# A layer norm at the entry of four phases: who copies to bf16, how the chunks are split over the engines, and which queue parks X

**Profile.** The page is one execution under the profiler, slowest core; times in us unless marked ns, Lnnn a source line. Parts: engine busy times, 40 slices in busy tenths (PEclk is TensorE's granted clock), DMA queues, the critical chain, the costliest instruction groups (busy, mean ns, idle before and its releaser), DMA issues.

```text
span 10959.3 us, 88805 instructions; the slowest of 8 cores (10835.5 to 10959.3 us)
## 1 busy us (share of the span) xinstructions
PE 6038.9 (55%) x20128; PEld 1887.2 (17%) x20128; DVE 3199.6 (29%) x5889; ACT 2751.5 (25%) x3584; POOL 733.8 (7%) x888
## 2 busy tenths in 40 slices
PE   1167763557774567772444444444355666456674
PEld 0021211112221112220111111111111222112221
DVE  0130015442213432204333333333443221443122
ACT  0037651231101231102333333333123100132010
POOL 2100003110001100003000000001210000210000
PEclk9978886667776667775666666666677888668896
DMA  9800011014440004341000000001102344002444
GB/s 110 86 9 1 1 31 20 1 24 103 100 104 22 1 22 100 94 109 36 5 5 6 6 6 6 5 5 34 20 1 48 97 107 100 1 1 55 110 111 111
DMA packets 1045861, 496.24 MB, mean 45 GB/s; under 512 B 885824, under 2 KB 932160, under 8 KB 1044320
## 3 DMA queue, kind: packets, MB, share of 16 engines
q1 hardware_dynamic: 883264, 412.95, 15.3%
q0 software_dynamic: 134464, 52.44, 5.0%
q10 hardware_dynamic: 27648, 25.18, 0.8%
HBM read 504.84 MB, written 67.10 MB: 52 GB/s over the span
## 4 chain that ended last, share of the span: by engine, by line
PE 33%; DMA 19%; DVE 16%; ACT 14%; issue 10%; POOL 3%; DVEq 1%; another core or an unknown queue 1%; ACTq 1%; SPq 1%; POOLq 0%
DMA PT<-w2C 8%; DMA KD<-w1C 5%; PE SP L1300 5%; ACT PT L666 4%; DMA BC<-x 3%; PE PVa L1242 2%; PE PVb L1252 2%; ACT PT L1682 2%; ACT PT L1060 1%; PE PVa L1079 1%; PE SP L1242 1%; PE SP L1111 1%; DVE PT L1069 1%; PE SP L1252 1%; DMA TMPE<-TMPB 1%
## 5 line engine op out<-in xcount | busy, mean ns | idle before, releaser
L1300 PE MATMUL SP<-B,PT 128*128 128x512 bf16 (+1 forms) x2816 | 988.4, 493 | 527.9 <-DMA PT<-w2C 514.4
L861 PE MATMUL SP<-WSLOT,B 128*128 128x512 bf16 x1536 | 454.0, 462 | 457.9 <-DVE B L848 261.9
L666 ACT ACTIVATE PT<-SP 128x1024 bf16<-128x1024 f32 x512 | 523.8, 1023 | 302.9 <-PE SP L652 190.3
L1060 ACT ACTIVATE PT<-SP 128x1024 bf16<-128x1024 f32 x448 | 458.3, 1023 | 375.8 <-PE PVb L1086 200.8
L1300 PEld LDWEIGHTS SP<-B,PT 128*128 128x128 bf16 (+1 forms) x2816 | 269.7, 111 | 1257.4 <-issue 1191.0
L1313 DVE SCALAR_TENSOR_TENSOR X<-SP,B2C,X 128x512 f32<-128x512 f32 x128 | 96.2, 751 | 1216.9 <-PE SP L1300 1206.9
L1069 DVE TENSOR_TENSOR PT<-PT,MASKS 128x1024 bf16<-128x1024 bf16 x448 | 320.4, 715 | 348.3 <-ACT PT L1060 337.6
L1682 ACT ACTIVATE PT<-SP 128x1024 bf16<-128x1024 f32 x320 | 327.4, 1023 | 307.4 <-PE SP L1664 223.0
L545 DVE TENSOR_TENSOR AR<-PVa,TMP 64x512 bf16<-64x512 f32 x96 | 65.6, 683 | 1089.4 <-ACT TMP L541 1089.4
L1037 PE MATMUL SP<-B,AR 64*128 64x512 bf16 x448 | 221.7, 521 | 262.1 <-ACT PT L1060 173.5
L1260 ACT ACT_TABLE_LOAD x16 | 20.5, 1283 | 1354.3 <-PE SP L1252 1354.3
(11 more groups left out here) (267 smaller groups left out, 10925.2 us busy)
## 6 DMA issues: line engine op xcount, KB each, us to landing
KD<-w1C SPq DMA_DIRECT2D x672, 256.0 KB, 3.7
PT<-w2C SPq DMA_DIRECT2D x672, 256.0 KB, 2.6
w1C<-fw POOLq DMA_DIRECT2D x84, 256.0 KB, 25.4
xpark<-X ACTq DMA_DIRECT2D x64, 256.0 KB, 9.9
WSLOT<-wqkvC SPq DMA_DIRECT2D x4, 3072.0 KB, 11.3
BC<-xpark SPq DMA_DIRECT2D x44, 256.0 KB, 3.5
w2C<-fw POOLq DMA_DIRECT2D x42, 256.0 KB, 59.1
BC<-x SPq DMA_DIRECT2D x128, 64.0 KB, 8.0
```

Source lines behind the costliest of these rows:

```text
L666: se = sop(lambda e, sl=sl: e.activation(PT[:, 2 * sl:2 * sl + 2, :], SP[:, 1024 * sl:1024 * sl + 1024], AF.Exp), waits=wE)
L861: sh=sh, ring=ring: e.matmul(PB[bank][:, :], ZBr(c, ring, 1 + 128 * q + sh, 128), WSLOT[:, c, 512 * part:512 * (part + 1)], start=(c == 0) ...
L1060: se = sop(lambda e, sl=sl: e.activation(PT[:, 2 * sl:2 * sl + 2, :], SP[:, 1024 * sl:1024 * sl + 1024], AF.Exp, scale=8.0), waits=wE)
L1300: ot=ot, oi=oi: e.matmul(PB[oi][:, :], bass.AP(PT, 1024 * par + 128 * ot, [[4 * 512, wid], [1, 128]]), B[0:wid, 512 * pr:512 * (pr + 1)], ...
```

**Old kernel.**

| what | us |
|---|---|
| time before, median of 2 runs | 11021.36 (10963.52 to 11079.2) |
| the profiled execution, its time | 10960.88 |
| its span on the slowest core | 10959.3 |
| spans of the 8 cores | 10835.5 to 10959.3 |
| entry of attention A | about 492 to 600 |
| entry of the first FFN phase | about 1590 to 1700 |
| entry of attention B | about 4985 to 5120 |
| entry of the second FFN phase | about 7569 to 7700 |

**Task.**

```python
x = hidden_states                       # (8, 2048, 1024) f32
x = x + attn_a(layernorm(x), ...)       # 16 heads, one K/V head
x = x + ffn(layernorm(x), ...)          # two layers of local attention + MLP
x = x + attn_b(layernorm(x), ...)       # latent attention, causal
x = x + ffn(layernorm(x), ...)          # the same two layers again

def layernorm(x, eps=1e-5):
    m = mean(x, -1); v = var(x, -1)
    return (x - m) / sqrt(v + eps)
```

**Patch.**

`snap` now casts chunks 0 to 3 on ScalarE and chunks 4 to 7 on VectorE, for every caller; GpSimd casts none. In `mat` with gp=True VectorE has chunks 0 to 4 and GpSimd 5 to 7. The 32 DMAs that park X are issued by the sync queue, where ScalarE's queue issued them. The rest follows from these three: the waits that named chunk 4, and the projection of attention B that asks which engine wrote its chunk.

```diff
-        vchunks = range(0, 4 if gp else NCH)
-        gchunks = range(4, NCH) if gp else []
+        vchunks = range(0, 5 if gp else NCH)
+        gchunks = range(5, NCH) if gp else []
 
         def snap(tb):
             lo = 1 + 512 * tb
-            for c in vchunks:
+            for c in range(4):
+                s_snap[tb] = sop(lambda e, c=c, lo=lo: e.copy(
+                    Bs(c, lo, 512), Xs(c, lo, 512)),
+                    waits=[(S["s"], S["s"].n)])
+            for c in range(4, NCH):
                 v_snap[tb] = vop(lambda e, c=c, lo=lo: e.tensor_copy(
                     Bs(c, lo, 512), Xs(c, lo, 512)),
                     waits=[(S["v"], S["v"].n)])
-            for c in gchunks:
-                g_snap[tb] = gop(lambda e, c=c, lo=lo: e.tensor_copy(
-                    Bs(c, lo, 512), Xs(c, lo, 512)),
-                    waits=[(S["gc"], S["gc"].n)])
 
         def stats(tb):
             lo = 1 + 512 * tb
-            deps = [(S["v"], v_snap[tb])]
-            if gp:
-                deps.append((S["gc"], g_snap[tb]))
+            deps = [(S["v"], v_snap[tb]), (S["s"], s_snap[tb])]
...
-                        (w_extra if c == 4 else []))
+                        (w_extra if c == 5 else []))
...
-                d_park[tb] = dma("scalar", psem[tb],
+                d_park[tb] = dma("sync", psem[tb],
                                  xpark[c, :, lo:lo + 512],
                                  Xs(c, lo, 512),
...
-                        w0 += [(S["v"], v_mat[tb]) if hp < 4 else
+                        w0 += [(S["v"], v_mat[tb]) if hp < 5 else
                                (S["gc"], g_mat[tb])]
```

More of the change, by code:

```diff
@@ L425, in entry_ln @@
         v_snap = [0] * NTB
-        g_snap = [0] * NTB
+        s_snap = [0] * NTB
         v_mat = [0] * NTB
         g_mat = [0] * NTB
-        vchunks = range(0, 4 if gp else NCH)
-        gchunks = range(4, NCH) if gp else []
+        vchunks = range(0, 5 if gp else NCH)
+        gchunks = range(5, NCH) if gp else []
         def snap(tb):
             lo = 1 + 512 * tb
-            for c in vchunks:
+            for c in range(4):
[3 more added lines that the diff above has]
+            for c in range(4, NCH):
                 v_snap[tb] = vop(lambda e, c=c, lo=lo: e.tensor_copy(
@@ L485, in mat @@
                         waits=[(S["gc"], S["gc"].n), (S["v"], v_bc)] +
-                        (w_extra if c == 4 and hh == 0 else []))
+                        (w_extra if c == 5 and hh == 0 else []))
                     g_mat[tb] = gop(
```

**Estimate beforehand.** Four entries change: ScalarE's queue starts the FFN entries' chain, VectorE bounds their blocks, GpSimd's passes hold attention B. Gains 42 + 8 + 8 + 21 = 79 us from about 10965 give 10885; predicted 10890 us, range 10810 to 10990.

**After the run.** Faster: a run takes 0.75% less time than it did.

The kernel after took 10932.46 us (median of 29 runs, 10815.14 to 11025.08), the kernel before 11010.58 us (28 runs). The ratio is 0.9925, with a 95% interval of 0.9901 to 0.9949: 83 us faster (0.0075 x 11010.58), between 56 and 109. That is within 2%. Ratios leave out runs in which one half of the chip was disturbed.

What follows compares the result with a forecast made beforehand.

Steps and rivals of the forecast that it cites:

- The queue, forecast 42 us: Both FFN entries: with sync issuing the parking DMAs, first squares wait only some 3 us for copies; 42 us back together.
- the 18 of the forecast: Second FFN entry: 18 us back, where ScalarE's queue held the first square for 19.6 us.
- the 24: First FFN entry: 24 us back, where ScalarE's queue issued parking DMAs for 26.6 us before the first square.
- the parking of the first block lands in time: FFN entry: the first block's eight parking DMAs land by about 1603, before its normalizing starts near 1609.
- The opposite way: Fifth chunk costs 38 us over twelve blocks, parking gates first normalizing, queue returns nothing; near 11000 us; no separate chance given.
- Attention A, forecast 8 us: Attention A's entry: halving VectorE's 4.17 us of casts per block saves 8 us.
- Attention B, forecast 21 us: Attention B's entry: 16 us from GpSimd's shorter passes, 7 from its casts, less 2 at the end, leaving 21 us.
- forecast 5.4: Attention B: GpSimd's passes are 5.4 us shorter per block with one chunk less, 16 us over three blocks.
- forecast 7: Attention B's first block: no more waiting for GpSimd's casts behind its DMA issues, 7 us saved.
- forecast 2: Attention B's end: VectorE's extra chunk takes 2 us back.
- Blocks of the FFN entries, forecast 8 us in all: FFN blocks, bound by VectorE: GpSimd stops earlier, later passes run at 0.8 us instead of 1.5; 1 us saved a block.

Runs made afterwards that it cites:

- the two half-changes: The kernel before with only the 32 parking DMAs moved to sync, ratio 0.9981; the kernel after with these DMAs back on ScalarE's queue, ratio 1.0013.

**Why the prediction was right, and where a term was off.**

The forecast was 10890 us from a run of about 10965, a gain of 79 us or 0.7%, within 2%. Measured were 10932.46 against 11010.58 us, ratio 0.9925, about 83 us. The absolute time came out higher because the kernel before did: the forecast started from 10965, near the faster of two runs, and the median of 28 was 11010.58. The four entries lost 77.5 us. That this meets the forecast 79 so closely is partly luck, as two misses cancel: the queue gave 5 us more than forecast, and the blocks of the FFN entries 5 us less.

**The main cause** is that ScalarE's queue no longer issues the 32 DMAs that park X. In each FFN phase ScalarE has to square the first block before anything is normalized, and its queue issued DMAs for 26.62 us first (first FFN phase, core 6). With only these DMAs moved to sync, and nothing else of the change, the two FFN entries shrank by 26.6 and 20.1 us, 46.7 of the 77.5 us that the four entries lost. With everything else of the change but these DMAs left on ScalarE, the FFN entries became 6 and 5 us longer than before and the kernel was no faster than before (ratio 1.0013, 0.9991 to 1.0036).

**The queue, forecast 42 us: right in kind, 46.7 measured.** The step was: the queue's hold, less 3 us for the casts, comes back. In the first FFN phase it was read from one core, 26.6 us. The mean over the cores was 29.4, and the first square came 29.1 us into the entry before and 2.9 with only the parking moved. In the second phase the 19.6 us are those of a row of 28 DMAs, and less 3 they give 16.6, not the 18 of the forecast. The whole row, with the line that waits for it:

```profile
7567.50 21.90 ACTq L215 DMA_DIRECT2D xpark<-X  x32
...
7589.62 0.63 ACT L363 ACTIVATE TMPA<-B 128x512 bf16<-128x512 bf16 x1 [25.69 <-DMA xpark<-X]
```

So 18 was too small by 2 for the measured 20.1, and the 24 by nearly 3 for 26.6. The casts did cost some 3 us. That the parking of the first block lands in time held in the kernel after on 14 of 16 FFN entries, where GpSimd's first pass starts 0.90 to 0.92 us behind the copy, as in later blocks. With only the parking moved it started up to 2.2 us late on six of 16, but no entry grew by it. The opposite way, where parking takes the whole gain and the fifth chunk costs 38 us, did not occur.

The page "DMA: Bandwidth & Descriptors" of the Trainium skill (Issuing engines are not separate DMA queues) says that issuing from several engines saves only the sequencer's time, usually small beside the DMA itself. The trace agrees with the first half: the bytes moved no faster, at 147, 281 and 297 GB/s in the first three stretches of 10 us of the parking before (core 6) and at 188, 175 and 124 after (core 4). It differs on the second: that time was 26.62 us on ScalarE, and on the path. How much of it is starting DMAs and how much is waiting for the DMA engines, no run here separates.

**Attention A, forecast 8 us: right, 7.7.** GpSimd has no part there, and four casts less on VectorE shortened the period of a block from 26.7 to 24.5 us.

**Attention B, forecast 21 us: right, 19.9.** GpSimd's passes bound a block. The period went from 28.8 to 24.1 us (4.7 a block; forecast 5.4), the first block came 7.3 us earlier (forecast 7), and VectorE's extra chunk at the end cost 1.5 (forecast 2). With four chunks each but all else of the change, the entry took 113.0 us against 101.2 after and 121.1 before, and VectorE waited 32.5 us for GpSimd in three blocks, against 15.1.

**Blocks of the FFN entries, forecast 8 us in all: mis-sized, some 3.** This is the term whose mechanism was off. The step was that VectorE's fifth chunk is paid for as GpSimd stops earlier, saving 1 us in each of eight blocks. Two periods of an entry did shrink from 25.4 to 24.6 us. But the third was 24.8 and 25.1 already, and in the last block, with no casts beside it, the two extra passes are simply added: its tail grew from 12.8 to 13.4 us. Between the kernel with only the parking moved and the kernel after, the entries fell from 106.1 to 104.9 and from 107.0 to 105.0 us. With the rest of the change but four chunks for each engine they were 104.8 and 105.0: those 3 us come from the casts, and the fifth chunk gives the FFN entries nothing.

What the trace shows of that: VectorE's passes take 0.69 us alone, and 1.39 to 1.75 beside GpSimd's; its casts take 0.43 alone and 1.13 beside them (median of 12, core 4). ScalarE's cast of the same tile stays between 620 and 622 ns, throughout the kernel. The page "SBUF — State Buffer" of the Trainium skill (SBUF: two separate sides) has VectorE and GpSimd share one pair of ports, which one instruction locks whole, while ScalarE waits for neither. The slower VectorE and the constant ScalarE agree with that; that the lock is whole, no run here shows.

**What to carry to other kernels.**

A DMA costs its issuer's queue more than a moment: ask what compute stands behind it in program order, and issue bulk transfers at the head of a phase from an engine that has nothing else to do. If work is moved onto an engine, first clear its queue: with the DMAs still there, the 2.74 us of casts only added to the wait. Where VectorE and GpSimd share elementwise work, read in each phase which of them the next step waits for: the same fifth chunk was worth 11.8 us in attention B and nothing in the FFN entries.

**What was not expected of the hardware.**

- How long a queue is held by issuing depends on more than the number of DMAs. For the same 8.4 MB, 32 DMAs held ScalarE's queue for 26.62 us on core 6 and 32.16 on core 0, and 4 DMAs of 2 MB still for 14.22 us (core 0), with single issues of 0.60, 3.77 and 9.36 us. So merging DMAs brought about half of what moving them brought: 25.0 of 46.7 us in the two FFN entries.
- The traces tie the length of that hold to the neighbour core. Take cores 0 and 1, 2 and 3, 4 and 5, 6 and 7 as pairs: the five kernels with 32 DMAs have 40 such pairs in the two FFN phases. Where the two cores began to park over 32 us apart (5 pairs), all ten holds were 21.7 to 22.8 us. Where they began under 5 us apart (5 pairs), they were 29.3 to 42.6 us. Of the 35 pairs that began within 25 us, the core that began second was held longer in 34. These starts are counted from each core's own first instruction, and no run set them, so this is a connection seen in the traces and not a tested cause.
- Moving the issuer also made the entries alike: the first FFN entry spread over 125.1 to 138.7 us between cores before, and over 104.1 to 105.7 after. The hold still varies, 24.4 to 36.6 us on sync, but ScalarE no longer waits for it.
- Open: whether the whole-kernel ratios of the two half-changes (0.9981 and 1.0013), both some 0.2 to 0.3% above what their entries give (0.9958 and 0.9984), hide a second effect. Their intervals are about 0.0023 to each side, and the medians alone give 0.9970 and 0.9991, nearer to the entries. That the first entry began later in the profiled runs of all four experiments (501 to 507 us, against 488 and 491 in the kernels before and after) doesn't explain it, as the ratios are against the kernel before of the same time.
